# A two-layer graph network: where the third weight block is loaded, and in which order VectorE prepares the second tile

## What was changed

The third weight block (block 0) is requested after the store of the first x1 tile instead of ahead of it. On VectorE the low part of block 1 moves behind the sum of the second tile, and the low part of block 0 moves behind the norm of the second tile. TensorE and ScalarE transpose and keep the second tile after the product of block 1 with the first tile, instead of after that of block 2.

```diff
@@ tables
-        turn_after1 = {(2, i): i + 1 for i in range(NT - 2)}
+        turn_after1 = {(2, i): i + 1 for i in range(1, NT - 2)}
+        turn_after1[(1, 0)] = 1
@@ sync_program
             load_w1(1)
             load_x0(3)
             load_x0(4)
-            e.wait_ge(S.turned0, ROWS0 - 1)
-            load_w1(0)
             for i in range(NT):
...
                 store_x1(i)
                 if i == 0:
+                    e.wait_ge(S.turned0, ROWS0 - 1)
+                    load_w1(0)
                     for t in range(5, 9):
                         load_x0(t)
@@ dve_program
             first_norm(0)
             rest_w1(2)
             rest_x1(0)
-            rest_w1(1)
             for i in range(1, NT):
                 first_sum(i)
+                if i == 1:
+                    rest_w1(1)
                 if 1 < i < 4:
                     rest_x1(i - 1)
                 first_stats(i)
-                if i == 1:
-                    rest_w1(0)
                 if i >= 4:
                     rest_x1(i - 1)
                 first_norm(i)
+                if i == 1:
+                    rest_w1(0)
             rest_x1(NT - 1)
```

## What the kernel has to compute

```python
# x: 1250 nodes x 768; src, dst: 21250 edges. Layer 0: graph attention, 12 heads of 64
x = _layernorm(x + _L0_gnn_ref(x, src, dst, ...))         # this result is called x1 in the kernel

def _L1_gnn_ref(x, ...):                                   # layer 1: attention, 4 heads of 256, then 1 head of 768
    xl = (x @ W1).reshape(n, heads, out_ch)                # W1 is 768 x 1024
    ...
    h = h + (h0 @ Wr1 + br1)                               # Wr1 is 768 x 1024
    ...
x = _layernorm(x + _L1_gnn_ref(x, ...))
```

## The kernel as it stood

| | before |
|---|---|
| time, median of 3 runs | 1205.38 us (1203.26 to 1206.70) |
| the profiled execution's own time | 1204.81 us |
| its span | 1203.1 us |
| TensorE busy (matmul) | 1086.7 us, 90% |
| VectorE busy | 1004.9 us, 84% |
| ScalarE busy | 655.1 us, 54% |
| GpSimd busy | 154.3 us, 13% |
| chain that ended last, by engine | TensorE 44%, VectorE 36%, issue 13%, ScalarE 3%, DMA 2% |

### One profiled run, no edit

How to read it: one execution, slowest core, us unless ns; L and a number is a source line. 1 busy time by engine, 2 the same in 40 slices (tenths; PEclk the granted TensorE clock), 3 DMA queues, 4 the chain that set the end, 5 groups by cost and what they waited for, 6 DMA issues and landing times.

```text
span 1203.1 us, 20807 instructions
## 1 busy us (share of the span) xinstructions
PE 1086.7 (90%) x7873; PEld 909.9 (76%) x7873; DVE 1004.9 (84%) x1730; ACT 655.1 (54%) x1070; POOL 154.3 (13%) x155
## 2 busy tenths in 40 slices
PE   5887679999898888699999899999879999999996
PEld 2543556666666666599999899999878888788885
DVE  6888999999999999795884699999897755277864
ACT  6443989999999999322200367666711321232431
POOL 1000000000000000100037021110610015321111
PEclk8999879999999999899999999999989999999998
DMA  3011302020202110553145600203041114245111
GB/s 139 27 53 54 128 1 86 1 87 1 86 8 80 44 49 28 183 178 118 43 136 175 227 18 28 79 1 139 3 175 53 41 66 166 78 140 191 66 63 49
DMA packets 39858, 98.94 MB, mean 82 GB/s; under 512 B 4467, under 2 KB 17147, under 8 KB 39765
## 3 DMA queue, kind: packets, MB, share of 16 engines
q1 hardware_dynamic: 39766, 97.66, 23.5%
HBM read 70.74 MB, written 26.90 MB: 81 GB/s over the span
## 4 chain that ended last, share of the span: by engine, by line
PE 44%; DVE 36%; issue 13%; ACT 3%; DMA 2%; DVEq 1%; POOL 1%; SPq 0%; POOLq 0%; ACTq 0%
PE psum L999 13%; PE psum L916 13%; DVE R L1527 12%; PE psum L1027 9%; DVE R L1513 6%; DVE R L1666 5%; DVE R L1676 5%; PE psum L695 3%; DVE et_lo L1693 1%; PE psum L980 1%; PE psum L799 1%; DMA x_spill<-R 1%; DVE LC L1491 1%; PE psum L1010 1%; PE psum L964 1%
## 5 line engine op out<-in xcount | busy, mean ns | idle before, releaser
L858 PE MATMUL psum<-ident,R 128*128 128x128 f32 (+3 forms) x1200 | 160.2, 283 | 46.3 <-ACT R L1148 46.1
L858 PEld LDWEIGHTS psum<-ident,R 128*128 128x128 f32 (+3 forms) x1200 | 130.1, 144 | 87.7 <-ACT R L1148 74.9
L1527 DVE CUSTOM_DVE_ANT_0 R<-R,LC 128x1250 f32<-128x1250 f32 x120 | 175.0, 1459 | 0.0
L1148 ACT ACTIVATE R<-R,row_max 128x1250 f32<-128x1250 f32 x120 | 161.4, 1345 | 5.4 <-DVE row_max L1527 4.0
L872 PE MATMUL psum<-R 128*64 128x256 f32 (+3 forms) x1200 | 151.6, 393 | 0.0
L1164 ACT COPY R<-psum 128x1280 f32<-128x1280 f32 x120 | 143.1, 1193 | 2.1 <-PE psum L858 1.9
L916 PE MATMUL psum<-w_hi,x1T_hi 128*128 128x256 f32 (+1 forms) x480 | 136.0, 283 | 2.9 <-issue 1.6
L916 PE MATMUL psum<-w_lo,x1T_hi 128*128 128x256 f32 (+1 forms) x480 | 134.8, 281 | 0.0
L916 PE MATMUL psum<-w_hi,x1T_lo 128*128 128x256 f32 (+1 forms) x480 | 134.6, 280 | 0.0
L1971 POOL TENSOR_TENSOR rstd<-rstd,minus_half 128x1 f32<-128x1 f32 (+1 forms) x40 | 31.9, 799 | 719.3 <-DVE rstd L1540 719.3
L1513 DVE SCALAR_TENSOR_TENSOR R<-R 128x1250 f32<-128x1250 f32 x80 | 121.8, 1522 | 0.0
(11 more groups left out here) (223 smaller groups left out, 2584.5 us busy)
## 6 DMA issues: line engine op xcount, KB each, us to landing
R<-rows_spill SPq DMA_DIRECT2D x20, 625.0 KB, 5.4
rowbuf<-rows_spill SPq DMA_DIRECT2D x14, 625.0 KB, 5.2
lc_spill<-LC SPq DMA_DIRECT2D x9, 625.0 KB
LC<-lc_spill SPq DMA_DIRECT2D x9, 625.0 KB, 6.0
res_spill<-colbuf SPq DMA_DIRECT2D x36, 128.0 KB, 2.5
R<-res_spill SPq DMA_DIRECT2D x9, 512.0 KB, 3.4
R<-in_x_dram SPq DMA_DIRECT2D x1, 3456.0 KB
res_spill<-R SPq DMA_DIRECT2D x9, 384.0 KB
```

Source lines behind the costliest of these rows:

```text
L858: last = e.transpose(turn0[r % 2][0:m, s, 0:n_dst], ring[0:n_dst, r % RING0, s * P:s * P + m], ident[0:n_dst, 0:n_dst])
L1148: e.activation(ring[0:m, r % RING0, :], ring[0:m, r % RING0, :], ACT.Exp, bias=row_max[0:m, r % RING:r % RING + 1], scale=-1.0, accum_out= ...
L1527: e.tensor_tensor_reduce(slot, slot, LC[0:m, i, :], 1.0, MIN_CEILING, ALU.add, ALU.min, row_max[0:m, r % RING:r % RING + 1]).then_inc(S.le ...
```

## Timing with the edit

The kernel needs nearly the same time, 0.28% less.

| | before | after |
|---|---|---|
| time, median (range; runs) | 1204.76 us (1202.61 to 1206.70; 9) | 1201.39 us (1198.66 to 1202.38; 9) |
| ratio | 1 | 0.9972, 95% interval 0.9961 to 0.9984 |
| span of the profiled execution | 1203.1 us | 1199.7 us |
| the profiled execution's own time | 1204.81 us | 1201.39 us |
| TensorE busy, VectorE busy | 1086.7, 1004.9 us | 1088.9, 1004.8 us |

The kernel became 3.4 us faster (1204.76 - 1201.39), with an interval of about 1.9 to 4.7 us. The busy times do not show it (TensorE's is even 2.2 us higher); what went away is waiting.

A forecast was written before the change was run, and what follows sets the result against it. The prediction took VectorE's chain behind the first x1 tile's store, then TensorE, as the bound. Store 3.0 us less, reorder 0.2 us more: 1205.4 - 2.8 = 1202.6 us, range 1199.5 to 1206.0.

The forecast's parts named there:

- within 0.3%: Whole kernel: a time within 0.3% of the time before, given a chance of 0.60.
- The path at the change: First x1 tile: VectorE, after one wait on its store, carries the chain to 524.91; then TensorE takes over without a gap.
- five loads: Transfer queue: the first x1 tile's store takes 7.56 us behind five loads, three of them weight blocks of 768 KB.
- 3.0 us less: First x1 tile's store: about 4.5 us instead of 7.56, after a later store that took 4.21 us.
- The reorder: VectorE up to the third tile's sum: no work removed; waiting for GpSimd's power costs about 0.2 us more.
- gives the chain nothing: Second x1 tile ready some 4.5 us earlier, TensorE's 6.96 us idle time shrinks; the chain gains nothing.
- The cost beside the path: Third weight block lands later: its cast moves from 491.35 to about 494, the first product from 495.06 to near 497.
- that slack: TensorE at the first product: it can start near 497 rather than 495.06 at no cost.
- the way to slower: Third block lands near 498, first product waits until 501, TensorE late at lower clock: 1208 us; slower had chance 0.10.
- The hand-on to the end: TensorE stretch behind 524.91: it passes the whole 2.8 us on to the kernel's end.

## Looking back

### Why the prediction was right, and which of its steps were not

The main cause. The third weight block, 768 KB, stood in the transfer queue ahead of the store of the first x1 tile, and VectorE may not form that tile's low part until the store has landed. With the block behind it the store took 4.71 us instead of 7.56, and with this move alone, the order of all other work left as it was, it took 3.15 and 3.18 us and the kernel had ratios of 0.9985 and 0.9974. With the new order alone the store took 6.98 us and the ratio was 0.9996 (0.9984 to 1.0008). The load's place makes the gain, and the whole change came out 3.4 us faster (ratio 0.9972, 0.9961 to 0.9984), in a second set of runs 0.9962 (0.9950 to 0.9974). The prediction had 2.8 us, inside the measured interval of 1.9 to 4.7 us, and "within 0.3%" as the likeliest outcome; the two sets fall on either side of that line, at 0.28% and 0.38%.

The Trainium skill, page "DMA: Bandwidth & Descriptors", section "Queues, rings and completion order", says that each transfer engine takes its descriptors in ring order, and that a transfer's completion write lands only after all earlier writes of that engine. By that rule a store is at least as late as what was issued ahead of it on the same engines, and the trace agrees: before, the engines moved 51 to 389 GB/s in every half microsecond from 478.5 to 492, and the store, last in that line, landed at 493.96.

Point by point:

- The path at the change was said to be the store, then VectorE. That held in the first trace. It was not the whole: the chain of a second trace of the kernel before runs on TensorE from the second tile's transposes at 504.71 without a gap, 57.9 us up to the last tile's. Two chains ended nearly together, and both start from the first store.
- The store was said to stand behind five loads. When it was issued, at 486.40, about 2.3 of their 3.15 MB had moved, so it stood behind about one block, the moved one. That fits both results: moving this block quickened the store, and moving a second one as well did not quicken it further (at most 4.61 us).
- The store was put at 4.5 us, 3.0 us less. It measured 4.71 in the first trace of the changed kernel and at most 3.28 in the second; four traces with only this block moved give 3.15 to 4.71, a mean near 3.6, where the kernel before has 7.56 and 7.58. So the saving was 2.9 to 4.4 us from trace to trace, and 3.0 lies at its lower end. The term was taken from a single later store of 4.21 us, and that row was itself a long one, since the same store caused no wait in the second trace of the same kernel. That the sum came near the measured 3.4 us is partly luck: along the chain that the prediction followed, 1.1 of the 3.85 us between the two first traces came from a wait for the third tile's store, which no term of the prediction held, and which comes and goes in executions of one kernel.
- The reorder was said to take no work from VectorE's chain and to cost 0.2 us, because the second tile's norm no longer hides behind a low part. In sum it measured 0.1 us: from the landing of the first store to the third tile's sum VectorE took 10.31 us before and 10.41 after. The step itself cost what was said, 0.2 us (from the second tile's last statistic to the third tile's sum 3.17 us instead of 2.94), and 0.1 us came back ahead of it. It stayed this small because GpSimd's power took 0.55 us in the new order, against 2.00 us where it ran beside that low part. The Trainium skill, page "SBUF — State Buffer", section "SBUF: two separate sides", says that VectorE and GpSimd share a port pair that one of them holds for a whole instruction while the other is blocked; the 2.00 against 0.55 us agree with it.
- The step that failed in its reasoning: that the second tile's coming earlier, and TensorE's idle time ahead of its transposes shrinking, "gives the chain nothing". Before the change TensorE was busy for 10.00 of the 10 us from 505 to 515 and 9.86 of the next 10, so its work behind those transposes was as long as VectorE's and had to come in too. The number survived because an earlier store pulls both chains in alike. A change that shortened only VectorE's chain would, by these rows, gain little: in the second trace of before the third tile's wait of 1.01 us was absent, and the last tile's transposes came no sooner (75.8 us after the store's issue against 75.6, of which TensorE's slower pace in that trace is about 0.5).
- The cost beside the path was sized well: the third block's cast was put at about 494 and was at 493.29, the first product at 497 and was at 496.12. But TensorE does not always have that slack. In the second trace of the changed kernel, where the store was quick, the chain runs over the block's own landing (6.21 us), two products and the second tile's transposes. With one more block moved behind the store that path took all: first product at 498.44, VectorE waiting 2.06 us for the transposed second tile, ratio 1.0000. That is the mechanism of the way to slower that the prediction named (late block, late first product, TensorE at a lower clock), and the changed kernel stands next to it.
- The hand-on to the end held: 3.53 us at the 504-matmul stretch near 571, 3.4 us in the span.

What stays open: whether the new order adds to the load. The load alone timed 0.0013 and 0.0012 worse in ratio, within the intervals, and 0.9 us by the medians where the two were timed side by side (1201.07 and 1200.22 us); its two traces show no loss, but they are of executions quicker than its median. The run with two blocks moved has 1.4 to 1.6 us of gain left at the last tile's transposes (74.2 against 75.6 and 75.8 us) and none in its time. In that trace the rest of the span, behind those transposes, took 642.2 us, and 639.7 to 641.6 us in the other seven traces, so part of the gain was lost further on, where this change does not act; its interval also reaches down to 0.9988.

### What to carry to other kernels

Look at what stands ahead of a transfer that gates compute, and put bulk loads that are needed later behind it; but count what the late load gates in turn, since an engine that works in order holds everything written behind its wait. Before relying on a chain, take the busy share of the second engine in the same stretch: at 10.00 of 10 us, as here, a second chain can end with the first, though the chain of waits names only one. And one row of a transfer's time is a sample; read it in several stores or several traces before a sum rests on it.

### What the hardware showed that was not expected

The landing of a store scatters. The third tile's 384 KB store held VectorE up by about 1.0 us in three of eight traces (4.21, 4.25 and 4.20 us from issue) and 0.61 us in a fourth (3.81), and not at all in the other four. The kernel before and the changed kernel each have it in one of their two traces and not in the other. Transfers also end in a thin tail, here between 486 and 495 us in the kernel after (40 slices, GB/s):

```profile
GB/s 382 396 137 82 14 14 109 423 273 328 314 218 96 169 305 259 364 369 273 350 373 364 341 187 77 23 23 27 23 23 5 0 0 0 0 0 0 0 0 0
```

The moved block's last 1.1 to 1.2 us of traffic go at 23 to 27 GB/s, about a sixteenth of the peak rates beside them: that fits one of the 16 engines still working, and the cast had to wait for it. Nothing was run to tell which engine, or why.

TensorE's pace differs between executions of one kernel: a tile's 54 matmuls took 6.38 us throughout the second trace of before and with two blocks moved, and 6.29 to 6.30 us in the other six traces, all at a granted clock of 1.00 in the stretch from 525 to 570. Over the five or six tiles that follow one another there this is about 0.5 us.

After idle time TensorE ran for some microseconds below its full clock. These are the stretches of the run with two blocks moved (columns as above):

```profile
486.00:495.00 9.00, 6.44 (x46) 4.26 (x46) 5.96 (x8) 3.50 (x4) 0.00 (x0) 0.81 0.77 247
495.00:505.00 10.00, 7.14 (x36) 6.77 (x36) 9.12 (x13) 2.52 (x5) 0.55 (x1) 0.66 0.55 197
505.00:515.00 10.00, 9.69 (x83) 9.48 (x82) 7.08 (x13) 3.10 (x6) 0.55 (x1) 1.00 0.45 143
```

TensorE had been idle for 3.95 us up to 497.24. With a mean granted clock of 0.66 in that stretch, thus partly at 1.2 and partly at 2.4 GHz, the 36 matmuls took 7.08 us; at the full clock two thirds of a tile's 6.30 us for 54 are 4.2 us. In the changed kernel's second trace, with 0.83 there, they took 6.01 us: TensorE began them at 495.64 with about 0.12 us from one matmul to the next, needed 0.21 us from about 496.8 to 500.0, and 0.12 us again behind that. So the low clock came a little after the work had begun again, not at once.
